# Unused products on TensorE in two waits, and an expert's first weights in two transfers

## The chip, the cores and the metric

The kernel runs on one core of a Trainium2 chip. The metric is device microseconds of one execution. The engines are PE (TensorE), DVE (VectorE), ACT (ScalarE), POOL (GpSimd) and SP (SyncE), which here only issues transfers.

## What is computed

Four sequences of 1024 tokens with 256 features go through a selective state-space layer and then through a feed-forward layer whose weights are those of one of eight experts, chosen for each sequence from its last token. Both are modulated by a small vector `c`. Everything is float32.

```python
mod = (silu(c) @ wmod).reshape(4, 6, 1, -1)
sa, ca, ga, sb, cb, gb = (mod[:, i] for i in range(6))
h = layernorm(x) * (1 + ca) + sa
# attn(h): layer norm, in_proj, causal conv + silu, x_proj, dt, scan over 1024 steps with 16 states, gate, out_proj
x = x + ga * attn(h)
h = layernorm(x) * (1 + cb) + sb
# ffn(h): pick expert e by the last token; gelu(h @ W1[e] + b1[e]) @ W2[e] + b2[e], then Wo
x = x + gb * ffn(h)
```

## The kernel before

Each engine has its own instruction stream, written out by hand, and the streams meet at semaphores. The 4096 tokens are cut into eight sections of 512. A section's scan takes 16 slots, one for each state; in a slot ACT writes the decay `pA`, POOL writes the input `h`, DVE scans (L937) and adds into `y` (L947), and PE transposes `h` (L1155). All other work is laid between these steps by tables of positions. The work has three parts:

- **The head** (about the first 62 us) prepares section 0 before any scan can run. PE first multiplies `c` by the modulation weights `wm` (L1397, L1406), then waits for the normalised tokens `hn`, which come from DVE, POOL and ACT. It then transposes them (`hnT`, L1218), ACT copies the result out of PSUM (L720), and PE does the input projection (`in2`, `in3`, `in0`, `in1`: L1228), the convolution (`conv0`, `conv1`: L1241) and the projections `dr`, `dt` and `bc` (L1259, L1278). From `bc` come rows that SP writes to DRAM and reads back spread over the partitions as `b_bc` (L427); POOL's first product (L559) needs them. DVE does the other half of the convolution (L1009, L1012) and afterwards the modulation vectors (from L1107 on), and then the first steps of `delta` (L1018).
- **The scan**, 128 slots, with the feed-forward work of earlier pieces (256 tokens each) among them. `load_expert(b)` on SP fetches the expert's `w_1`, `b1_c`, `w_2` and `b2_c` for sequence b (L483 to L487) once for each of the four sequences.
- **The tail**, an order written out by hand (`TAIL`), after the last scan. It picks the expert of the last sequence, loads its weights and takes its four pieces through `up` (L1312), gelu, `down` (L1325) and `eout` (L1340, L1343). Piece (3, 3) comes first. PE's `up0` waits for `s_e1` to reach 32 for each sequence: `w_1` and `b1_c` add 16 each when they land.

The semaphore `s_sch` counts DVE's steps in choosing the expert, and `s_prow0` counts DVE's two reads of `pY` in the head. `pY` is a PSUM bank that the head uses for the first modulation product, the scan for section outputs, and the tail for the expert's logits.

## Time and profile before

| | us |
|---|---|
| median of 3 runs | 1186.96 |
| lowest and highest of them | 1183.93, 1189.75 |
| the profiled execution, its own time | 1193.61 |
| its span in the trace | 1191.8 |

All times within the kernel are microseconds from the start of that span. A float32 matmul stands in the trace as two records of PE, so a row "x8" is four of the program's matmuls. The granted clock (PEclk) is a share of TensorE's full clock: 1.00 is 2.4 GHz and 0.50 is 1.2 GHz.

### The profile page before, as it was taken

The numbers are of one execution on the slowest core, as the hardware profiler recorded it, in microseconds if no ns is written. First come the engines' busy times: TensorE is split into PE (matmuls) and PEld (weight loads), VectorE is DVE, ScalarE is ACT, GpSimd is POOL, SyncE is SP. The second block draws the span as 40 slices with busy tenths as digits, with TensorE's granted clock in tenths as the row PEclk, the third lists the DMA queues.
The fourth block names the chain that finished last, engine by engine and source line by source line (L and its number), as shares of the span: only waits on it lengthen the run. The fifth ranks groups of instructions, "written<-read, shape, count | busy, mean of one in ns | idle before, by whom it ended". The sixth has DMA issues, their size and how long they took to land.

```text
span 1191.8 us, 13992 instructions
## 1 busy us (share of the span) xinstructions
PE 938.1 (79%) x4280; PEld 633.2 (53%) x4280; DVE 1016.5 (85%) x1306; ACT 719.2 (60%) x1161; POOL 925.0 (78%) x578
## 2 busy tenths in 40 slices
PE   4957677788669787978889786978888887657778
PEld 1335335544455466645665465636665466545666
DVE  2578979999899999999989989999989799879710
ACT  1435667457646677468666776568666866457342
POOL 5078889997998799878988799878988798669200
PEclk9977878797879898989899898989899899779889
DMA  5022301211115312320134202321133212311011
GB/s 149 16 71 73 100 24 45 96 64 45 45 58 162 101 54 71 124 71 24 54 125 145 82 32 78 117 71 39 58 114 106 82 58 88 131 55 33 4 45 36
DMA packets 64827, 87.79 MB, mean 74 GB/s; under 512 B 15722, under 2 KB 52590, under 8 KB 63726
## 3 DMA queue, kind: packets, MB, share of 16 engines
q1 hardware_dynamic: 61570, 86.89, 22.9%
q8 instruction: 35, 0.57, 0.2%
q10 hardware_dynamic: 3184, 0.02, 0.2%
q14 instruction: 38, 0.31, 0.1%
HBM read 70.80 MB, written 16.09 MB: 73 GB/s over the span
## 4 chain that ended last, share of the span: by engine, by line
PE 39%; DVE 19%; issue 18%; ACT 12%; POOL 10%; DMA 1%; ACTq 1%; DVEq 0%; POOLq 0%; SPq 0%
DVE h L937 8%; DVE y L947 7%; PE pH L1155 7%; PE pp L1259 5%; POOL h L559 5%; PE pp L1228 4%; PE pq L1325 3%; PE pq L1367 3%; PE pq L1312 2%; ACT pA L673 2%; PE pY L1163 2%; PE pp L1241 2%; PE pA L1312 1%; POOL z L568 1%; ACT L666 1%
## 5 line engine op out<-in xcount | busy, mean ns | idle before, releaser
L559 POOL TENSOR_TENSOR h<-du,b_bc 128x1024 f32<-128x1024 f32 x256 | 604.2, 2370 | 97.6 <-PE pH L1155 49.4
L673 ACT ACTIVATE pA<-delta,A_c 128x512 f32<-128x512 f32 x512 | 350.8, 692 | 223.1 <-DVE h L937 222.1
L1155 PE MATMUL pH<-ident,h 128*128 128x128 f32 x1536 | 262.1, 300 | 128.9 <-DVE y L947 88.1
L937 DVE TENSOR_TENSOR_SCAN h<-pA,carry,h 128x512 f32<-128x512 f32 x256 | 321.8, 1273 | 12.8 <-ACT pA L673 12.6
L937 DVE TENSOR_TENSOR_SCAN h<-pA,h 128x512 f32<-128x512 f32 x256 | 307.2, 1213 | 26.5 <-ACT pA L673 24.0
L1155 PEld LDWEIGHTS pH<-ident,h 128*128 128x128 f32 x1536 | 195.9, 153 | 220.8 <-DVE y L947 121.2
L947 DVE SCALAR_TENSOR_TENSOR y<-pH,C_t,y 128x512 f32<-128x512 f32 x384 | 281.1, 732 | 36.8 <-PE pH L1155 36.2
L568 POOL TENSOR_TENSOR z<-h,c_bc 128x512 f32<-128x512 f32 x128 | 163.4, 1276 | 48.7 <-DVE h L937 48.7
L1228 PE MATMUL pp<-hnT,w_in 128*128 128x512 f32 x248 | 124.7, 614 | 7.1 <-ACT y L808 3.6
L1241 PE MATMUL pp<-xpre,diag_w 128*128 128x512 f32 x224 | 108.5, 594 | 0.0
L1163 PEld LDWEIGHTS pY<-ident,z 128*128 128x128 f32 x512 | 69.7, 154 | 41.7 <-issue 29.4
L1163 PE MATMUL pY<-ident,z 128*128 128x128 f32 x512 | 85.9, 295 | 4.6 <-POOL z L568 4.6
L1259 PE MATMUL pp<-xs,w_x 128*128 128x512 f32 (+1 forms) x120 | 72.9, 753 | 19.6 <-ACT xs L763 19.6
L1312 PE MATMUL pq<-h2T,w 128*128 128x256 f32 x192 | 58.3, 432 | 8.9 <-issue 4.7
L1325 PE MATMUL pq<-g,w 128*128 128x256 f32 x192 | 57.1, 434 | 3.7 <-ACT g L825 3.7
L1228 PEld LDWEIGHTS pp<-hnT,w_in 128*128 128x128 f32 x248 | 42.7, 198 | 31.9 <-issue 22.6
L1259 PEld LDWEIGHTS pp<-xs,w_x 128*128 128x128 f32 (+1 forms) x120 | 23.0, 209 | 55.6 <-issue 54.0
L1367 PE MATMUL pq<-w_out,yg_c 128*128 128x256 f32 x176 | 46.5, 393 | 5.2 <-DVE x L1064 3.7
L1312 PEld LDWEIGHTS pq<-h2T,w 128*128 128x128 f32 x192 | 37.8, 214 | 21.5 <-ACT h2T L853 7.3
L1241 PEld LDWEIGHTS pp<-xpre,diag_w 128*128 128x128 f32 x224 | 37.3, 190 | 20.0 <-issue 19.7
L1367 PEld LDWEIGHTS pq<-w_out,yg_c 128*128 128x128 f32 x176 | 33.4, 196 | 23.4 <-issue 20.6
L738 ACT COPY sres<-pp 128x512 f32<-128x512 f32 x32 | 18.7, 585 | 44.8 <-PE pp L1228 44.6
(210 smaller groups left out, 1205.2 us busy)
## 6 DMA issues: line engine op xcount, KB each, us to landing
b_bc<-brow_d SPq DMA_DIRECT2D x64, 512.0 KB, 3.7
c_bc<-crow_d SPq DMA_DIRECT2D x64, 128.0 KB, 4.1
yg_d<-yg_s SPq DMA_DIRECT2D x7, 1024.0 KB, 4.9
yg_c<-yg_d SPq DMA_DIRECT2D x12, 512.0 KB, 5.7
w<-in_L_ffn_W SPq DMA_DIRECT2D x8, 512.0 KB, 4.0
x_t<-in_L_attn_x SPq DMA_DIRECT2D x7, 512.0 KB, 4.4
hx_d<-x_t SPq DMA_DIRECT2D x7, 512.0 KB, 2.9
hx_c<-hx_d SPq DMA_DIRECT2D x12, 256.0 KB, 5.6
```

What stands on the lines that cost most here:

```text
L559: gp.tensor_tensor(h[:, i % HB, two, :], du[:, S % 2, two, :], b_bc[:, i // 2 % 2, i % 2:i % 2 + 1, :].to_broadcast((P, 2, TL)), ALU.mult) ...
L568: gp.tensor_tensor(z[:, j % ZB, :, :], h[:, j % HB, :, LA * P:], c_bc[:, j // 2 % 2, j % 2:j % 2 + 1, :].to_broadcast((P, KI, P)), ALU.mul ...
L673: nc.scalar.activation(exp_place(i, dt), delta[:, S % 2, dt, :], ACT.Exp, scale=A_c[:, dt, n:n + 1]).then_inc(s_dA, 1)
L937: nc.vector.tensor_tensor_scan(h[:, i % HB, dt, :], exp_place(i, dt), h[:, i % HB, dt, :], first, ALU.mult, ALU.add).then_inc(s_scan, 1)
L947: nc.vector.scalar_tensor_tensor(y[:, S % 2, lt, :], pH[(NV * j + lt) % 2][:, :], C_t[:, S % 2, lt, n:n + 1], y[:, S % 2, lt, :], ALU.mult ...
L1155: last = nc.tensor.transpose(pH[(NV * j + lt) % 2][:, dt * P:(dt + 1) * P], h[:, j % HB, dt, lt * P:(lt + 1) * P], ident[:, :])
L1163: last = nc.tensor.matmul(pY[:, dt * P:(dt + 1) * P], z[:, j % ZB, dt, :], ident[:, :], start=False, stop=(j % NS == NS - 1), is_transpose ...
L1228: last = nc.tensor.matmul(bank_of(k, name)[:, :], w_in[:, kd, part + kk * P:part + (kk + 1) * P], hnT[:, kd, :], start=(kd == 0), stop=(kd ...
L1241: last = nc.tensor.matmul(bank_of(k, name)[:, :], diag_w[:, kk, tap, :], xpre[:, kk, tap:tap + TL], start=(tap == 0), stop=(tap == KC - 1))
L1259: last = nc.tensor.matmul(bank_of(k, name)[0:rows, :], w_x[:, kk, cols], xs[:, kk, :], start=(kk == 0), stop=(kk == KI - 1))
L1312: last = nc.tensor.matmul(bk(step[:3])[:, (kk % 2) * CH:(kk % 2 + 1) * CH], w_1[:, kd, kk * P:(kk + 1) * P], w.h2T[:, kd, :], start=(kd == ...
L1367: last = nc.tensor.matmul(bk("oproj")[:, j * D:(j + 1) * D], w.yg[:, kk, j * P:(j + 1) * P], w_out[:, w.par, kk, :], start=(kk == 0), stop ...
```

## The change

The program's PE stream gets a helper, `keep_warm`, that multiplies the identity by something already in SBUF and writes to `pY`; nobody reads the result. It is called with five products in the head, after the modulation products and a wait for DVE's two reads of `pY`, and with four in the tail, before `up0` of piece (3, 3). In `load_expert`, `w_1` is fetched in two halves of its columns. The first half and `b1_c` count on `s_e1` as before; the second half counts on a new semaphore `s_e1h`, for which PE waits before the third of the four column blocks. This holds for all four sequences.

```diff
--- before.py
+++ after.py
@@ -232,6 +232,7 @@
 
         s_x, s_prow, s_pch, s_pst, s_prs, s_hm, s_hn = (sem("s_x"), sem("s_prow"), sem("s_pch"), sem("s_pst"),
                                                         sem("s_prs"), sem("s_hm"), sem("s_hn"))
+        s_e1h = sem("s_e1h")
         s_nrm, s_yl, s_hl = sem("s_nrm"), sem("s_yl"), sem("s_hl")
         s_hxm, s_hx, s_hxd, s_move, s_pp, s_ppf = (sem("s_hxm"), sem("s_hx"), sem("s_hxd"), sem("s_move"), sem("s_pp"),
                                                    sem("s_ppf"))
@@ -480,8 +481,10 @@
                 sp.wait_ge(s_si, b + 1)
                 e = sp.value_load(sel_i[0:1, 0:1], min_val=0, max_val=NE - 1)
                 wait(sp, s_upo, 8 * b)
-                sp.dma_start(w_1[:, :, :], W1[ds(e, 1), :, :].rearrange("e (k p) f -> p (e k) f", p=P)).then_inc(s_e1, 16)
-                sp.dma_start(b1_c[:, :], b1[ds(e, 1), :].rearrange("e (k p) -> p (e k)", p=P)).then_inc(s_e1, 16)
+                for half, done in ((slice(0, F // 2), s_e1), (slice(F // 2, F), s_e1h)):
+                    sp.dma_start(w_1[:, :, half], W1[ds(e, 1), :, half].rearrange("e (k p) f -> p (e k) f", p=P)).then_inc(done, 16)
+                    if done is s_e1:
+                        sp.dma_start(b1_c[:, :], b1[ds(e, 1), :].rearrange("e (k p) -> p (e k)", p=P)).then_inc(s_e1, 16)
                 wait(sp, s_dno, 4 * b)
                 sp.dma_start(w_2[:, :, :], W2[ds(e, 1), :, :].rearrange("e (k p) f -> p (e k) f", p=P)).then_inc(s_e2, 16)
                 sp.dma_start(b2_c[:, :], b2[ds(e, 1), :].rearrange("e (k p) -> p (e k)", p=P)).then_inc(s_e2, 16)
@@ -1308,6 +1311,7 @@
                             pe.wait_ge(s_sch, 10 * b + 1)
                     if kk == 2:
                         pe.wait_ge(s_upo, 2 * m if tail else 2 * m + 1)
+                        pe.wait_ge(s_e1h, 16 * (b + 1))
                     for kd in range(KD):
                         last = nc.tensor.matmul(bk(step[:3])[:, (kk % 2) * CH:(kk % 2 + 1) * CH],
                                                 w_1[:, kd, kk * P:(kk + 1) * P], w.h2T[:, kd, :],
@@ -1391,6 +1395,11 @@
                     pe.wait_ge(s_nav, b + 1)
                     nc.tensor.matmul(bk("sel1")[0:1, 0:NE], nav[:, :], w_p2[:, :], start=True, stop=True).then_inc(s_s1, 1)
 
+            def keep_warm(src, n):
+
+                for _ in range(n):
+                    nc.tensor.matmul(pY[:, :], ident[:, :], src, start=True, stop=True)
+
             pe.wait_ge(s_cs, 1)
             pe.wait_ge(s_wm, 16)
             for kk in range(KD):
@@ -1406,6 +1415,8 @@
                             last = nc.tensor.matmul(mod_banks[i][0:NB, :], c_T[:, kk, :], wm[:, kk, i * 512:(i + 1) * 512],
                                                     start=(kk == 0), stop=(kk == KD - 1))
                         last.then_inc(s_mod, 1)
+                    pe.wait_ge(s_prow0, 2)
+                    keep_warm(wm[:, 0, 0:TL], 5)
                 for step, k in pre_steps(-1, pos):
                     pre(step, k)
             for i in range(SLOTS):
@@ -1419,6 +1430,9 @@
                 for p in range(4):
                     scan_part(i, p)
             for step, piece in TAIL:
+                if (step, piece) == ("up0", (NB - 1, 3)):
+                    pe.wait_ge(s_sch, 10 * (NB - 1) + 1)
+                    keep_warm(w_in[:, 0, 0:TL], 4)
                 post(step, piece, True)
```

In the order of PE's instructions, the head of the kernel before reads as follows (operation, output, the two operands, shape, count):

```order
L1397 MATMUL pY<-h,c_T 128x512 x2
L1406 MATMUL pA<-h,c_T 4x512 x4
L1406 MATMUL pq<-h,c_T 4x512 x2
L1218 MATMUL pp<-ident,hn 128x128 x8
L1228 MATMUL pH<-hnT,w_in 128x512 x4
```

The same place of the changed kernel:

```order
L1406 MATMUL pY<-h,c_T 128x512 x2
L1415 MATMUL pA<-h,c_T 4x512 x4
L1415 MATMUL pq<-h,c_T 4x512 x2
L1401 MATMUL pY<-h,ident 128x512 x5
L1221 MATMUL pp<-ident,hn 128x128 x8
L1231 MATMUL pH<-hnT,w_in 128x512 x4
```

Five products of 512 columns now stand between the modulation products and the transposes of `hn`; `wm` lies in the buffer named `h`. PE's order in the tail before, from the last `oproj` work to `up` of piece (3, 3) and the transposes that follow:

```order
L1340 MATMUL pp0<-w_o,h2T 128x256 x2
L1343 MATMUL pp0<-ident,r2T 128x128 x2
L1312 MATMUL pA0<-xpre,w_1 128x256 x4
L1312 MATMUL pA1<-xpre,w_1 128x256 x4
L1377 MATMUL pH1<-ident,xs 128x128 x4
```

And in the changed kernel:

```order
L1344 MATMUL pp0<-w_o,h2T 128x256 x2
L1347 MATMUL pp0<-ident,r2T 128x128 x2
L1401 MATMUL pY<-w_in,ident 128x512 x4
L1316 MATMUL pA0<-xpre,w_1 128x256 x4
L1316 MATMUL pA1<-xpre,w_1 128x256 x4
L1381 MATMUL pH1<-ident,xs 128x128 x4
```

Four products stand ahead of `up0`. On SP, the last `load_expert` before (ISA rows compute the address from the expert's number):

```order
L483 DMA w_1<-in_L0_ffn_W1 128x2x512
L484 ISA
L484 DMA b1_c<-in_L0_ffn_b1 128x4x1
L486 DMA w_2<-in_L0_ffn_W2 128x4x256
L487 ISA
```

And in the changed kernel:

```order
L485 DMA w_1<-in_L0_ffn_W1 128x2x256
L487 ISA
L487 DMA b1_c<-in_L0_ffn_b1 128x4x1
L485 ISA
L485 DMA w_1<-in_L0_ffn_W1 128x2x256
L489 DMA w_2<-in_L0_ffn_W2 128x4x256
```

The second half of `w_1` has moved behind `b1_c`, and the loads of `w_2` and `b2_c` are issued one transfer later.

## Rows read from the trace of the kernel before

**Rows 1.** The page's first part: busy time, share of the span, instructions.
```profile
PE 938.1 (79%) x4280; PEld 633.2 (53%) x4280; DVE 1016.5 (85%) x1306; ACT 719.2 (60%) x1161; POOL 925.0 (78%) x578
```

**Rows 2.** The chain that ended last, in the head: start, us, what.
```profile
25.65 1.98 PE pp L1218 x8
...
28.58 6.41 PE pH L1228 x8
34.99 3.43 PE pp L1228 x8
38.42 6.88 PE pH L1241 x16
...
57.65 4.41 DMA b_bc<-brow_d
```

**Rows 3.** Stretches: length, busy of PE, PEld, DVE, ACT, POOL, PEclk, DMA share, GB/s.
```profile
21.00:22.00 1.00, 0.52 (x2) 0.00 (x0) 0.77 (x7) 0.00 (x0) 0.18 (x2) 1.00 0.00 0
...
23.00:24.00 1.00, 0.00 (x0) 0.00 (x0) 0.00 (x0) 0.48 (x1) 0.92 (x3) 0.93 0.00 0
24.00:25.00 1.00, 0.00 (x0) 0.00 (x0) 0.00 (x0) 1.00 (x3) 1.00 (x3) 0.50 0.00 0
...
34.00:35.00 1.00, 1.00 (x4) 0.52 (x3) 0.96 (x2) 0.00 (x0) 0.00 (x0) 0.95 0.00 0
```

**Rows 4.** Instructions in order of time, head: start, length, operation, idle before.
```profile
19.64 1.88 PE L1406 MATMUL pq<-h,c_T 128*4 128x512 f32 x4
...
26.80 1.63 ACT L720 ACTIVATE hnT<-pp,nb_c,nw_c 128x512 f32<-128x512 f32 x2 [1.21 <-PE pp L1218]
...
51.57 0.75 DVE L1018 TENSOR_SCALAR delta<-pp,dtb_c 128x512 f32<-128x512 f32 x1 [4.54 <-ACT du L787]
```

**Rows 5.** The same view in the tail: four transposes and the ACT work behind them.
```profile
1132.95 0.66 PE L1377 MATMUL pH<-ident,xs 128*128 128x128 f32 x4 [0.41 <-DVE xs L1058]
...
1133.65 1.02 ACT L853 ACTIVATE xpre<-pH,post_col 128x256 f32<-128x256 f32 x2 [0.23 <-PE pH L1377]
```

**Rows 6.** The chain that ended last, in the tail.
```profile
1140.31 5.53 issue
1145.84 5.88 PE pA L1312 x16
...
1152.73 3.69 PE pA L1312 x16
```

**Rows 7.** Stretches of the tail, columns as in rows 3.
```profile
1143.00:1143.50 0.50, 0.00 (x0) 0.00 (x0) 0.50 (x2) 0.00 (x0) 0.13 (x1) 0.93 1.04 361
...
1150.00:1151.00 1.00, 1.00 (x6) 0.83 (x5) 0.00 (x0) 0.47 (x2) 0.00 (x0) 0.87 0.00 0
```

**Rows 8.** SP's issues in the tail: `w_1`, then `b1_c`.
```profile
1140.82 0.40 SPq L483 DMA_DIRECT2D w<-in_L_ffn_W  x1
1141.41 0.38 SPq L484 DMA_DIRECT2D b_c<-in_L_ffn_b  x1
```

**Rows 9.** Time to landing of these two, by line: L483, then L484.
```profile
DMA to landing us min/median/max: 3.2/3.2/3.2
...
DMA to landing us min/median/max: 4.3/4.3/4.3
```

**Rows 10.** POOL's waits over the whole span, the only one on a `b_bc` transfer.
```profile
POOL h L559 <- DMA b_bc<-brow_d: 31.8, 1, 31.8
```

**Rows 11.** PE in order of time at the scan's end, transposes alone.
```profile
1117.38 3.08 PE L1155 MATMUL pH<-ident,h 128*128 128x128 f32 x12 [1.06 <-DVE h L937]
1120.25 1.06 PE L1163 MATMUL pY<-ident,z 128*128 128x128 f32 x4
1121.10 2.56 PE L1188 MATMUL pp<-ident,y 128*128 128x128 f32 x12
```

**Rows 12.** Stretches there and in the head's last part, columns as in rows 3.
```profile
61.00:62.00 1.00, 1.00 (x9) 1.00 (x8) 1.00 (x2) 0.95 (x2) 0.00 (x0) 0.70 0.85 115
...
64.00:65.00 1.00, 0.71 (x4) 0.41 (x2) 0.00 (x0) 0.00 (x0) 1.00 (x1) 0.59 0.05 20
...
1122.00:1123.00 1.00, 1.00 (x5) 0.61 (x3) 0.69 (x1) 0.73 (x2) 0.00 (x0) 0.53 0.00 0
```

## The prediction, made before the changed kernel ran

> **What bounds the kernel now.** I read the page first. No engine is busy all the time; DVE comes nearest with 85% [rows 1]. That share is a mean over three parts, and the change touches two of them in which DVE is not the limit, so I went on to the chain that ended last, in the head and in the tail.
>
> In the head the chain is PE's for most of the time between 25.65 and 45.30: transposes of `hn`, then sixteen records of the input projection, then the convolution [rows 2]. The reader is to see that the first eight records of the projection take 6.41 us and the next eight 3.43 us, for the same shape. That is 0.80 against 0.43 us a record. The stretches say why: the granted clock falls from 1.00 to 0.50 at about 23.9, when PE has been idle since about 21.5, and comes back at about 34.1 (0.95 in 34 to 35) [rows 3]. The last modulation product ends at 21.52 [rows 4], the transposes start at 25.65. PE waited 4.1 us for `hn`, and paid for it afterwards.
>
> In the tail the chain shows 5.53 us of "issue" from 1140.31, in which PE waits for the last expert's first weights; then `up` of piece (3, 3) takes 5.88 us, and the same sixteen records of the next piece take 3.69 [rows 6]. Again the clock falls within the wait, at about 1143.4, and is back at about 1150.3 [rows 7].
>
> **The products in the head.** Five products are ten records. At full clock such a record takes 0.43 us [rows 2], so they take 4.3 us, from 21.4 or 21.5 to about 25.7. `hn` is ready at 25.65. I cost the products themselves at nothing, since the wait for `hn` covers them; without that cover they would cost their 4.3 us in full. What they bring is a PE that enters the transposes at full clock. Two parts of the path get shorter:
> - The transposes. At half clock ACT's copy of `hnT` starts at 26.80, 1.15 us after PE's start [rows 2, 4]. Four such transposes at full clock released ACT after 0.70 us [rows 5]. Saved: 0.4 us.
> - The projection. Its first eight records go from 6.25 us (28.58 to 34.83 by PE's own start times, 6.41 by the chain) to 3.43. Saved: 2.8 to 3.0, say 2.8.
>
> That is 3.2 us in the profiled execution. What comes next on the path has to follow, and here it does. The convolution is PE behind PE. DVE is in no hurry: before it forms `delta` it has been idle for 4.54 us [rows 4]. Its own work, the half convolution and the modulation vectors behind it, starts some 2.2 us sooner instead of 3.2 (it needs only the first two blocks of the projection, and then has 5.7 us of its own work for them), so its slack shrinks by 1.0 and stays at about 3.5. The rows for the scan go out as soon as PE and ACT have them, and POOL's one long wait of the span is the one for them, 31.8 us [rows 10]. So the scan starts sooner by the full amount, and everything after it is moved as a block.
>
> The 3.2 is one execution's. The clock's return is not tied to an instruction: here it came 5.5 us after the projection's start, and elsewhere a whole stretch at half clock was over in 3.4 us, from 61.3 to 64.8 [rows 12]. Work in a stretch at half clock loses half of its length. So the head's term lies between 1.7 (3.4 us at half clock, the transposes at full) and 3.2; I take 2.7.
>
> **The products in the tail.** Four products, eight records, 3.4 us, from 1140.2 to 1143.6. The wait for `s_sch` ahead of them is met by then, as it asks for the first step of a count that must be through before SP can issue the weights at 1140.82 [rows 8]. The weights come at about 1145.7, so there is 2 us of cover left. PE is idle for about 2 us instead of 5.5, and I expect the clock to stay: it fell after 2.4 us of idleness in the head and after 3.1 us here [rows 3, 7]. `up` of (3, 3) then costs 3.69 instead of 5.88, so 2.2 us less [rows 6]. Bounds: 1.7, by the shortest stretch at half clock as above, and 2.8, should the clock come back only after all of `up`. What follows is a chain of PE and ACT with no other input that is late: `w_2` is issued right behind and is needed only after the second `up`, which ended at 1156.4 [rows 6]. I take 2.2.
>
> **The two transfers.** In the tail `w_1` is issued at 1140.82 and lands 3.2 us later, at 1144.0; `b1_c` is issued at 1141.41 and lands 4.3 us later, at 1145.7, and PE starts at 1145.84 [rows 6, 8, 9]. So PE waits for the small transfer, not for the weights. Splitting the weights does not help `up0` by itself. It helps if `b1_c` is held up by the 512 KB ahead of it in the same queue. Then half of them are gone from its way: at the 361 GB/s of the trace [rows 7] 256 KB are 0.7 us. If `b1_c` is slow for its own sake, the gain is 0. I take 0.5, nearer the queue, since it landed last though small. The second half, issued at about 1142.0 behind it (0.6 us an issue [rows 8]), is needed only when the first eight records of `up` are done, 1.8 us after the start. It has to land by about 1147. Before, all of the same bytes had landed by 1145.7, and one more issue costs about 0.6 us, so 1146.3: hidden by 0.7 us. If it weren't, each us late costs one us.
>
> The Trainium skill ("DMA: Bandwidth & Descriptors", Bandwidth) asks for large transfers, since small ones run far below the peak rate. By that rule the halves would be slower together than the whole and this term would be nought or a small loss; the trace has no half to show it.
>
> In the scan the same edit adds three more issues of about 0.6 us to SP's queue, ahead of `b_bc` and `c_bc`. POOL never waits for a `b_bc` after the first [rows 10], so I cost it at 0; if that cover were gone it would be 3 times 0.6, 1.8 us.
>
> **The sum.** 2.7 + 2.2 + 0.5 = 5.4 us, between 3.4 (1.7 + 1.7 + 0) and 6.7 (3.2 + 2.8 + 0.7). Against the profiled execution's 1193.61 this gives 1188.2. That execution is 6.65 us above the median of the three other runs, all of which have both waits, so I take the difference from the median: 1186.96 - 5.4 = 1181.6. It is a gain of 0.45%, just inside the 0.5% (5.9 us) that a measurement of this kernel can tell from no change.
>
> **The rivals.**
> - *The scan keeps part of the head's gain.* DVE is busy 85% of the span [rows 1] and the scan has many meeting points, so a block moved by 2.7 us may come out moved by less. Against it: all engines start the scan from the same transfer. Half of the head's term lost gives 1186.96 - 4.05 = 1182.9. Chance 0.12.
> - *Transposes don't count as work for the clock.* Then from the products' end at 25.7 to the projection at 28.2 PE would look idle for 2.5 us, about what made it fall before. The head would keep the transposes' 0.4 and lose the rest if the clock fell there: 0.4 + 2.2 + 0.5 = 3.1, so 1183.9. Against it: from 1117.38 to past 1122.9 PE did nothing but transposes, and the clock rose from 0.50 to 1.00 at about 1122.9 (0.53 in 1122 to 1123) [rows 11, 12]. Chance 0.05. It is a rule of the Trainium skill ("TensorE: Matmul & The Clock Gate", Part 4: PE-mode transpose) that the full clock doesn't engage in transpose mode. By that rule this rival would be the forecast; this trace disagrees with it, with the 28 records of [rows 11].
> - *The products outlast the wait*, and the kernel is slower than before. They fit with nothing to spare in the head. If the clock came up only during the transposes, the twelve records of the modulation would take 0.80 us each instead of 0.43 (both from [rows 2]) and end 4.4 us later, at 25.9, and the ten of the products would take 8.0 and end at 33.9. The transposes would start 8.2 us late, and the full clock behind them gives back 3.2: head +5.0, with the tail's 2.7 less 2.3 in all, 1189.3. It is a loss from 5.9 us (3.2 + 2.7) of lateness on. Against it: PE was at full clock at the end of the modulation products (1.00 in 21 to 22, and 1.88 us for their last four records) [rows 3, 4]. Chance 0.04.
> - *The change does nothing for the clock,* because products with the identity might not count as work: then 1186.96 - 0.5 = 1186.5. Against it again the transposes, which also use the identity [rows 11]. Chance 0.05.
>
> The forecast, with both parts at work, has 0.74.
>
> **How the numbers follow.** The forecast's own values run from 1186.96 - 6.7 = 1180.3 to 1183.6; the runs of the kernel before spread by 5.8 us, so the two medians may each be off by one or two, which makes 1178 to 1186. The rivals at 1182.9 and 1183.9 lie inside it; those at 1186.5 and 1189.3 are outside. Faster by over 0.5% needs 1181.0 or less: from the forecast (0.74) a little over half of it, as the measurement may add to it, 0.40, and 0.02 from the others. Slower by over 0.5% is 0.04, the far rival and mishaps. The rest is 0.54.
>
> **What would show it.** In the head: ten extra records ending at 25.5 to 25.9, the granted clock at 1.00 from 21 to 40, ACT's copy of `hnT` 0.7 us after the transposes start, the projection's first eight records in 3.4 us, and the first `b_bc` issued at about 54.4 instead of 57.65. In the tail: eight records ending near 3.4 us after the last `eout`, no fall of the clock, `up` in 3.7 us, and `b1_c` landing 3.6 to 4.3 us after its issue, last before `up0` starts. The scan as long as before within a us or two. It would be wrong if the clock falls in the remaining wait, if `up1` waits for the second half, if the transposes start after 26.5, or if the scan takes back what the head gave.

## The result, and the profile after

The changed kernel took 1176.16 us (median of 6 runs, 1175.2 to 1181.55), the kernel before, beside it on the same chip, 1187.15 (6 runs). The ratio is 0.991 (0.989 to 0.994). I had forecast 1181.6, with a range of 1178 to 1186, so the time lies below the range. The profiled execution took 1175.2 us, with a span of 1173.4.

The page's first part and its PEclk line, after. The busy times are as before [rows 1]; less waiting made the gain.

```profile
PE 935.6 (80%) x4298; PEld 632.6 (54%) x4298; DVE 1017.1 (87%) x1306; ACT 719.8 (61%) x1161; POOL 925.2 (79%) x578
...
PEclk9978878898879898989999898989899898968899
```

**The head.** The chain that ended last, after (start, us, what). It answers to [rows 2].

```profile
21.16 4.49 PE pY L1401 x10
...
26.37 0.46 ACT hnT L723
...
27.96 3.67 PE pH L1231 x8
31.63 3.43 PE pp L1231 x8
35.06 6.88 PE pH L1244 x16
...
54.31 4.61 DMA b_bc<-brow_d
```

Stretches of the same part (columns as in rows 3), and instructions in order of time (start, length, operation, idle before), after:

```profile
24.00:25.00 1.00, 1.00 (x3) 0.38 (x2) 0.00 (x0) 1.00 (x3) 1.00 (x3) 1.00 0.00 0
...
34.00:35.00 1.00, 1.00 (x4) 0.48 (x3) 0.96 (x2) 0.00 (x0) 0.00 (x0) 1.00 0.00 0
```

```profile
25.67 1.09 PE L1221 MATMUL pp<-ident,hn 128*128 128x128 f32 x8
26.37 1.45 ACT L723 ACTIVATE hnT<-pp,nb_c,nw_c 128x512 f32<-128x512 f32 x2 [0.75 <-PE pp L1221]
...
48.21 0.75 DVE L1021 TENSOR_SCALAR delta<-pp,dtb_c 128x512 f32<-128x512 f32 x1 [3.60 <-ACT du L790]
```

The clock stays at 1.00 where it was 0.50 [rows 3]. The projection's first eight records take 3.67 us, not 6.41, and the first `b_bc` is issued at 54.31, not 57.65: 3.3 us sooner. POOL's one wait for it is shorter by as much (31.8 before [rows 10]):

```profile
POOL h L562 <- DMA b_bc<-brow_d: 28.6, 1, 28.6
```

**The tail.** The chain after, which answers to [rows 6], then SP's issues and the landings of `w_1`'s halves (L485) and of `b1_c` (L487), which answer to [rows 8, 9], then the remaining wait as a stretch [rows 7].

```profile
1125.74 3.44 PE pY L1401 x8
1129.17 0.82 issue
1129.99 3.71 PE pA L1316 x16
...
1134.71 3.69 PE pA L1316 x16
```

```profile
1126.26 0.40 SPq L485 DMA_DIRECT2D w<-in_L_ffn_W  x1
1126.88 0.38 SPq L487 DMA_DIRECT2D b_c<-in_L_ffn_b  x1
1127.77 0.37 SPq L485 DMA_DIRECT2D w<-in_L_ffn_W  x1
```

```profile
DMA to landing us min/median/max: 2.6/2.9/3.2
...
DMA to landing us min/median/max: 3.0/3.0/3.0
```

```profile
1129.50:1130.00 0.50, 0.01 (x1) 0.04 (x1) 0.00 (x0) 0.00 (x0) 0.00 (x0) 1.00 0.60 168
```

PE's wait is 0.82 us behind the products, not 5.53, and the clock stays. `up` takes 3.71 us, not 5.88. `b1_c` lands 3.0 us after its issue, not 4.3, and `up0` starts 3.7 us after the issue of `w_1`, not 5.0. That is 2.2 and 1.3, 3.5 us.

**What the two waits don't explain.** Head and tail together are 6.8 us; the two profiled spans differ by 18.4. From the first issue of `b_bc` to the last the kernel before took 1023.3 us and the changed one 1011.8. The scan has no unused product in it, so those 11.5 us had to be looked into. Most experiments below are about them.

### The profile page after: what moved, and what is told of

Its sections match the earlier page's. It is cut to its first block, busy times and chain, and to the rows that moved or that the text cites. A ratio compares the mean times of both kernels' runs of the same rounds, so it can differ in the third digit from the quotient of the medians.

```text
span 1173.4 us, 14056 instructions
## 1 busy us (share of the span) xinstructions
PE 935.6 (80%) x4298; PEld 632.6 (54%) x4298; DVE 1017.1 (87%) x1306; ACT 719.8 (61%) x1161; POOL 925.2 (79%) x578
## 4 chain that ended last, share of the span: by engine, by line
PE 40%; issue 17%; DVE 17%; POOL 12%; ACT 12%; ACTq 1%; DMA 1%; DVEq 0%; POOLq 0%; SPq 0%
DVE h L940 8%; DVE y L950 6%; PE pH L1158 6%; PE pp L1262 6%; POOL h L562 6%; PE pp L1231 4%; PE pq L1329 4%; PE pq L1371 2%; PE pq L1316 2%; ACT pA L676 2%; PE pY L1166 2%; PE pp L1244 2%; POOL z L571 2%; POOL delta L604 1%; PE pA L1316 1%
## 5 line engine op out<-in xcount | busy, mean ns | idle before, releaser
L1158 PE MATMUL pH<-ident,h 128*128 128x128 f32 x1536 | 256.5, 296 | 123.7 <-DVE y L950 84.3
L940 DVE TENSOR_TENSOR_SCAN h<-pA,carry,h 128x512 f32<-128x512 f32 x256 | 321.9, 1273 | 10.9 <-ACT pA L676 10.3
L1158 PEld LDWEIGHTS pH<-ident,h 128*128 128x128 f32 x1536 | 193.2, 151 | 211.3 <-DVE y L950 114.2
L1329 PE MATMUL pq<-g,w 128*128 128x256 f32 x192 | 59.6, 450 | 4.0 <-ACT g L828 4.0
L1316 PEld LDWEIGHTS pq<-h2T,w 128*128 128x128 f32 x192 | 37.3, 211 | 21.2 <-ACT h2T L856 7.4
L1329 PEld LDWEIGHTS pq<-g,w 128*128 128x128 f32 x192 | 39.3, 221 | 14.3 <-ACT g L828 9.3
```

What stands on the lines that cost most here:

```text
L940: nc.vector.tensor_tensor_scan(h[:, i % HB, dt, :], exp_place(i, dt), h[:, i % HB, dt, :], first, ALU.mult, ALU.add).then_inc(s_scan, 1)
L1158: last = nc.tensor.transpose(pH[(NV * j + lt) % 2][:, dt * P:(dt + 1) * P], h[:, j % HB, dt, lt * P:(lt + 1) * P], ident[:, :])
L1316: last = nc.tensor.matmul(bk(step[:3])[:, (kk % 2) * CH:(kk % 2 + 1) * CH], w_1[:, kd, kk * P:(kk + 1) * P], w.h2T[:, kd, :], start=(kd == ...
L1329: last = nc.tensor.matmul(bk("down")[:, kd * CH:(kd + 1) * CH], w_2[:, kk, kd * P:(kd + 1) * P], w.g[:, kk, :], start=(kk == 0), stop=(kk ...
```

## The experiments

In all, the kernel before ran 139 times, 6 beside the result and 133 beside these experiments. Its times stand in two groups with little between them: a short one of 59 runs under 1185.5 us with a mean of 1182.0, and a long one of 80 above, with a mean of 1188.5; only 5 lie from 1184 to 1186. The mean of all is 1185.7. Ratios below are to the before runs of the same chip. Diffs are against the changed kernel unless said.

**The parts alone.** Four kernels, each with part of the change.

*The split alone.*

```diff
-                    pe.wait_ge(s_prow0, 2)
-                    keep_warm(wm[:, 0, 0:TL], 5)
...
-                if (step, piece) == ("up0", (NB - 1, 3)):
-                    pe.wait_ge(s_sch, 10 * (NB - 1) + 1)
-                    keep_warm(w_in[:, 0, 0:TL], 4)
```

> The kernel before with w_1 in two halves on either side of b1_c, and no unused products. Theory A (the prediction's terms are right in kind, and the scan's shorter time in the profile of the changed kernel is one execution's clock pattern): the split is worth what b1_c gains in the tail, 1.3 us as the two traces show it (landing 3.0 instead of 4.3 us after its issue), and nothing in the scan: 1185.5 to 1186.5, ratio about 0.999. Theory B (the split is what shortened the scan, because b1_c also lands 1.4 us sooner there, 2.5 instead of 3.9, and PE holds the scan's transposes behind up0 until it does): 1.3 in the tail and 3 to 5 in the scan, 1181 to 1183, ratio 0.9955.

1183.19 us (12 runs, 1177.5 to 1189.4), ratio 0.997 (0.994 to 1.000), mean 1182.9. That is 3.1 below the mean of the before runs beside it, give or take 2.6, so the runs can't tell theory A's 1.3 from theory B's 4 to 6. The traces can: this one's tail is 2.6 us shorter (table below). Its scan is the longer of two lengths, which both come with the split and without it (shown further down). Theory B fell, and theory A had the tail's gain too small, since the clock gives some back too.

*The head's products alone* (one transfer of `w_1`, no products in the tail).

```diff
-                if (step, piece) == ("up0", (NB - 1, 3)):
-                    pe.wait_ge(s_sch, 10 * (NB - 1) + 1)
-                    keep_warm(w_in[:, 0, 0:TL], 4)
...
+                sp.dma_start(w_1[:, :, :], W1[ds(e, 1), :, :].rearrange("e (k p) f -> p (e k) f", p=P)).then_inc(s_e1, 16)
+                sp.dma_start(b1_c[:, :], b1[ds(e, 1), :].rearrange("e (k p) -> p (e k)", p=P)).then_inc(s_e1, 16)
```

> The kernel before with the five unused products of the head alone. Theory A: 2.7 to 3.3 us less, ratio 0.9975, and the scan as long as before. Theory C (the head's change also shortens the scan, for it moves the scan against whatever decides when TensorE's clock falls and rises): 6 to 8 us less, ratio 0.994.

1181.42 us (12 runs, 1178.9 to 1187.8), ratio 0.997 (0.994 to 0.999), mean 1182.6, 3.4 below the before runs beside it, give or take 2.0. First `b_bc` at 54.01.

*The tail's products alone,* against the kernel before:

```diff
+                if (step, piece) == ("up0", (NB - 1, 3)):
+                    pe.wait_ge(s_sch, 10 * (NB - 1) + 1)
+                    keep_warm(w_in[:, 0, 0:TL], 4)
```

> The kernel before with the four unused products of the tail alone. All theories: up of piece (3, 3) in 3.7 instead of 5.9 us, 2.2 us less, ratio 0.998; the stretch before the tail can't change, as nothing of it is touched. If the time falls by more than 3 us, the difference of the kernels' code or the chip's state between runs is what moves the scan, not an edit.

1182.82 us (12 runs, 1178.3 to 1189.9), ratio 0.997 (0.995 to 1.000), mean 1183.7, 2.3 below before, give or take 2.9. What these products do is read from the traces below.

*All nine products without the split,* run twice (the loads as in the head-only kernel):

> The changed kernel without the split: both sets of products, one transfer of w_1 as before. Theory A: 5 to 5.5 us less than before, ratio 0.9955. Theory B: the same 5 to 5.5, and the missing 5 are the split's. Theory C: 9 to 10 us less, ratio 0.992.

1181.02 us (12 runs), ratio 0.997 (0.994 to 0.999).

> The changed kernel without the split, in more runs. Theory D with the tails of the traces (b1_c 1.1 us later at up0 than with the split): mean 1.1 us above that of the changed kernel, about 1179. Theory B (the split shortens the scan as well): mean 4 us or more above it, 1182, as in the twelve runs of e4.

1180.13 us (12 runs), ratio 0.997 (0.995 to 1.000). Together 24 runs, mean 1181.7. Beside the before runs of their own chips the two sets are 3.8 and 3.7 us faster, where 5 to 5.5 had been expected. The changed kernel's mean over 30 runs (with the two repeats below) is 1178.4, so the split is worth 3.3 us, give or take 2.0, by the runs.

That is much more than `b1_c`'s 1.3 us, and the traces say why. PE in order of time in the tail, for the tail-only kernel, where the clock fell behind the products:

```profile
1136.88 3.60 PE L1397 MATMUL pY<-w_in,ident 128*128 128x512 f32 x8
1142.62 5.38 PE L1312 MATMUL pA<-xpre,w 128*128 128x256 f32 x16 [2.14 <-issue]
```

Its stretches (the third column from the end is PEclk):

```profile
1142.00:1143.00 1.00, 0.38 (x2) 0.39 (x3) 0.00 (x0) 0.00 (x0) 0.00 (x0) 1.00 1.03 328
...
1144.00:1145.00 1.00, 1.00 (x4) 0.82 (x3) 0.00 (x0) 0.00 (x0) 0.00 (x0) 0.50 0.08 26
```

The reader is to see that four products don't fill the wait while `b1_c` still lands late: 1.9 to 2.1 us stay idle, and `up` takes 5.38. The traces together, from the first issue for the last expert to the end of `up` of piece (3, 3):

| | idle before `up0` | issue to `up0` | `up` | sum |
|---|---|---|---|---|
| before | 5.53 | 5.02 | 5.87 | 10.9 |
| split alone | 3.59 | 3.08 | 5.26 | 8.3 |
| products, no split, first run | 1.88 | 4.81 | 3.69 | 8.5 |
| the same, second run | 2.08 | 5.00 | 5.38 | 10.4 |
| tail's products alone | 2.14 | 5.07 | 5.38 | 10.5 |
| changed | 0.82 | 3.73 | 3.69 | 7.4 |
| changed, third run | 0.28 | 3.20 | 3.69 | 6.9 |

So the tail's products by themselves gave 0.4 or 0.5 in two traces of three, and their full 2.4 in one. With the split the clock stayed in each trace with the tail's products. The mean sum of these three without the split is 9.8; with it, over all ten traces that have these products, it is 7.2 (6.7 to 7.9): 2.6 us, which agrees with the runs' 3.3.

**Is `b1_c` late for its queue?** One transfer of `w_1`, behind `b1_c`:

```diff
+                sp.dma_start(b1_c[:, :], b1[ds(e, 1), :].rearrange("e (k p) -> p (e k)", p=P)).then_inc(s_e1, 16)
+                sp.dma_start(w_1[:, :, :], W1[ds(e, 1), :, :].rearrange("e (k p) f -> p (e k) f", p=P)).then_inc(s_e1, 16)
```

> The changed kernel with one transfer of w_1 again, but b1_c issued ahead of it instead of behind it. If b1_c was late because of the bytes ahead of it, it now lands 2 to 2.5 us after its issue, w_1 becomes the last to land, 3.2 us after its own issue and 3.8 after the first, and PE starts up0 of (3, 3) at the same time as in the changed kernel (3.7 us after the first issue): same time as the changed kernel within 0.3 us in the tail. If b1_c is slow for its own sake, it lands 3.9 to 4.3 us after its issue, as before, and up0 starts 4.0 to 4.4 us after the first issue.

1181.68 us (12 runs), ratio 0.997 (0.995 to 1.000), mean 1181.4. Landings over its four sequences, `b1_c` (L483), then `w_1` (L484):

```profile
DMA to landing us min/median/max: 2.1/2.1/2.2
...
DMA to landing us min/median/max: 3.8/4.0/4.2
```

Alone at the front `b1_c` takes 2.1 us, not 4.3: the queue held it. But then the 512 KB land last, 4.2 us after an issue that is itself 0.6 us later. `up0` starts 4.9 us after the first issue, PE idles 1.98 us, the clock falls and `up` takes 5.38. Before, `up0` started 5.0 us after the first issue, and 4.8 to 5.1 in the six other traces with one transfer ahead of `b1_c`, so order alone wins nothing that stands out. With the halves it is 3.0 to 3.7 in all twelve traces that have them.

**Fewer or more records.** The same products as transposes, run once, and ten instead of five in the head:

```diff
-                    nc.tensor.matmul(pY[:, :], ident[:, :], src, start=True, stop=True)
+                    for dt in range(KI):
+                        nc.tensor.transpose(pY[:, dt * P:(dt + 1) * P], src[:, dt * P:(dt + 1) * P], ident[:, :])
```

> The changed kernel with transposes in place of the products: four of 128 columns for each product of 512, so as many columns, in both places. By the trace of the scan's end transposes count as work for the clock: no fall in the head up to 50 and none in the tail, head and tail as long as in the changed kernel. By the rival, that transpose mode does not count: the clock falls at 23 to 27 and returns at 31 to 35, falls again in the wait of the tail, and both stretches are as long as before the change (projection's first eight records 5 to 6.4 us, up of (3, 3) 5 to 5.9 us).

1181.9 us. A transpose is one record, so these are only half as long as the products. PE in order of time, in the head and in the tail:

```profile
21.09 2.40 PE L1402 MATMUL pY<-ident,h 128*128 128x128 f32 x20
25.18 1.09 PE L1221 MATMUL pp<-ident,hn 128*128 128x128 f32 x8 [1.68 <-ACT hn L713]
27.46 5.16 PE L1231 MATMUL pH<-hnT,w_in 128*128 128x512 f32 x8 [1.19 <-ACT hnT L723]
...
1132.87 1.91 PE L1402 MATMUL pY<-ident,w_in 128*128 128x128 f32 x16
1136.69 3.69 PE L1316 MATMUL pA<-xpre,w 128*128 128x256 f32 x16 [1.90 <-issue]
```

Stretches of the head and of the tail (the third column from the end is PEclk):

```profile
27.00:28.00 1.00, 0.54 (x1) 0.50 (x2) 0.00 (x0) 0.32 (x1) 1.00 (x3) 0.52 0.00 0
...
1133.00:1134.00 1.00, 1.00 (x12) 1.00 (x11) 0.97 (x3) 0.00 (x0) 0.00 (x0) 1.00 0.00 0
```

In the head the transposes left 1.68 and 1.19 us idle, the clock fell at 27.0 and was back at 30.5, and the projection took 5.16. That is as the rival had it, but it would also come of the shorter cover, so this half decides nothing. In the tail the rival's fall didn't come: with nothing but transposes on PE from 1132.9 to 1134.8 the clock stayed at 1.00. If they didn't count, PE would look idle for 3.8 us there, and it fell with 3.59 idle in the kernel with the split alone.

```diff
-                    keep_warm(wm[:, 0, 0:TL], 5)
+                    keep_warm(wm[:, 0, 0:TL], 10)
```

> The changed kernel with ten unused products in the head instead of five. If the wait for hn is what hides them, and they are full-clock records of 0.43 us, ten more records start the transposes 4.3 us later, at 29.9 to 30.0, and the first b_bc is issued 4.3 us later, at about 58.6, 1 us later than in the kernel before: the gain of the head is gone. If something else than PE sets the head, less than 4.3 of it shows.

1178.9 us, one run. The transposes start at 29.76, 4.1 us later than with five, and the first `b_bc` goes out at 58.33, 4.0 later: each us of lateness costs one.

> The changed kernel with ten products in the head, in repeated runs. In its one trace the transposes started 4.1 us later than with five and the projection still ran at full clock. Theory D: 4.1 us longer than the changed kernel as a mean (1178 over 18 runs), so 1182, in two groups of runs near 1179.5 and 1186. Theory E (the head's change shortens the scan in nearly every run): below 1180.

1179.59 us (12 runs, 1177.8 to 1180.9), ratio 0.996 (0.994 to 0.998). Its mean is 4.0 above the changed kernel's short group (1175.5, below), and it has no run of the long one, where theory D had two groups and a mean of 1182. Its trace also shows the second half of `w_1` late once. PE's order in its tail:

```profile
1135.02 1.97 PE L1316 MATMUL pA<-xpre,w 128*128 128x256 f32 x8 [0.21 <-issue]
1137.46 1.97 PE L1316 MATMUL pA<-xpre,w 128*128 128x256 f32 x8 [0.48 <-DMA w<-in_L_ffn_W]
```

**Seven products** in the head, the same edit with 7:

> The changed kernel with seven products in the head instead of five. The head is 1.3 to 1.7 us longer. If the moment at which the scan starts decides the share of long runs, the share is other than with five (13 of 30) and with ten (0 of 13). If ten products gave one group by chance, about 40% of the runs are long again: two groups near 1177 and 1183.5, mean 1180.

1178.45 us (12 runs), ratio 0.994 (0.992 to 0.996); eleven runs from 1176.2 to 1179.9 and one at 1186.4. In its trace the modulation was done 1.5 us sooner, so the transposes started at 25.72 and the trace lost nothing; the eleven runs' mean, 1178.0, is 2.5 above the changed kernel's short group.

**The changed kernel twice more,** no edit, to see whether its scan is always the short one.

> The changed kernel once more, in more runs. Theory D (the length of the scan depends on where TensorE's clock happens to fall and rise in it, which differs from run to run for every kernel, by 7 to 8 us between two groups of runs; the change itself brings only the head's and the tail's gain, 6 to 7 us in all, and the first six runs of it were mostly of the short kind): the runs fall into two groups, near 1175.5 and near 1182, about half in each, mean 6 to 8 us below that of before, ratio about 0.994. Theory E (the change shortens the scan too, in nearly every run): at least 10 of 12 runs below 1178, ratio 0.991 or less.

1176.54 us (12 runs, 1174.3 to 1184.4), ratio 0.993 (0.991 to 0.996).

> The changed kernel in twelve more runs, beside e11 on the same chip. Theory D: half to two thirds of the runs below 1178, the rest 1180 to 1185, mean 1178 to 1179. Theory E: nearly all below 1178.

1181.12 us (12 runs, 1174.0 to 1184.1), ratio 0.996 (0.993 to 0.999). The theory that the change always gives the short scan fell here. Its 30 runs are 17 from 1174.0 to 1177.0 (mean 1175.5) and 13 from 1180.6 to 1184.4 (mean 1182.2). Both groups lie 6.3 to 6.5 us under those of the kernel before (1182.0 and 1188.5). The 6 runs of the result held five of the low group.

**Where the two groups part.** The times between DVE's gates of the eight sections (us) show it:

| | 1 | 2 | 3 | 4 | 5 | 6 | 7 | 8 |
|---|---|---|---|---|---|---|---|---|
| changed, short | 149.9 | 121.6 | 127.4 | 129.7 | 131.3 | 131.1 | 131.6 | 122.7 |
| no split, second run, long | 149.7 | 124.1 | 127.8 | 132.1 | 132.7 | 131.1 | 131.5 | 122.7 |

Nine traces have the short row in columns 2 to 8, to 0.3 us, and four the long one. (The profiled executions of before and of the tail-only kernel are of longer kinds, 1056.5 and 1053.6 in sum against 1045 to 1048 and 1052 to 1053. The trace of the tail-only kernel, a long run of 1189.9 us, has its second section as short as the short row (121.6) and loses its time later, so the place shown next is not the only source of long runs. The head-only kernel's trace lies between the rows, with 123.1 in the second section alone.) In the long row the first 2.5 us are lost at one place of the second section: in its 15th slot PE waits for POOL's `z`. PE in order of time in the long trace, then its stretches, then DVE, which waits for PE twice:

```profile
310.31 1.12 PE L1163 MATMUL pY<-ident,z 128*128 128x128 f32 x4 [3.28 <-POOL z L568]
311.21 1.06 PE L1155 MATMUL pH<-ident,h 128*128 128x128 f32 x4
312.07 3.62 PE L1228 MATMUL pp<-hnT,w_in 128*128 128x512 f32 x4
```

```profile
290.00:295.00 5.00, 3.40 (x15) 1.64 (x13) 5.00 (x7) 3.30 (x7) 5.00 (x6) 0.80 0.00 0
295.00:300.00 5.00, 3.54 (x30) 3.35 (x31) 5.00 (x6) 4.59 (x8) 4.92 (x5) 1.00 0.02 3
...
312.00:317.00 5.00, 5.00 (x15) 2.60 (x14) 2.60 (x3) 1.27 (x3) 5.00 (x4) 0.61 0.00 0
```

```profile
312.31 0.75 DVE L947 SCALAR_TENSOR_TENSOR y<-pH,C_t,y 128x512 f32<-128x512 f32 x1 [1.68 <-PE pH L1155]
...
316.34 0.75 DVE L947 SCALAR_TENSOR_TENSOR y<-pH,C_t,y 128x512 f32<-128x512 f32 x1 [2.09 <-PE pH L1155]
```

The same in a short trace, the changed kernel's third run:

```profile
310.71 0.66 PE L1166 MATMUL pY<-ident,z 128*128 128x128 f32 x4 [2.61 <-POOL z L571]
```

```profile
290.00:295.00 5.00, 1.89 (x12) 1.12 (x11) 5.00 (x6) 3.30 (x6) 5.00 (x3) 1.00 0.00 0
295.00:300.00 5.00, 4.30 (x24) 3.79 (x23) 5.00 (x6) 4.59 (x7) 4.92 (x7) 0.60 0.01 3
...
312.00:317.00 5.00, 4.53 (x20) 2.38 (x18) 3.77 (x5) 3.44 (x7) 5.00 (x4) 1.00 0.00 0
```

```profile
311.85 0.75 DVE L950 SCALAR_TENSOR_TENSOR y<-pH,C_t,y 128x512 f32<-128x512 f32 x1 [0.79 <-PE pH L1158]
```

The long trace is at full clock from 295 to 300, gets to the wait sooner, waits 3.28 us and loses the clock in it. What stands right behind is dense, and DVE waits for it. The short trace came back to full clock sooner, had its next fall at 296, where DVE was never idle, and met the `z` with a wait of 2.61 and the clock up. Both spend time at half clock; in the short trace it costs nothing. In before and in the four traces of the long row the wait was 3.2 or 3.3 us and the clock fell 1.2 us before its end; in the twelve without added products there whose second section was short, the wait was 2.5 to 2.7 and it didn't. (In the head-only trace the wait was 3.21 and the clock fell 0.6 after its end, for half as long.) The length of a wait alone doesn't decide: in the tail it fell behind 1.98 us of idle time.

**A test of that place.** Three unused products ahead of that `z`, after a wait for DVE's reads of `pH`, on the changed kernel and on the kernel before:

```diff
+                if (S, n, p) == (1, 14, 0):
+                    pe.wait_ge(s_yv, NV * (i - 1) - 1)
+                    for _ in range(3):
+                        nc.tensor.matmul(pH[(NV * (i - 1)) % 2][:, :], ident[:, :], w_in[:, 0, 0:TL], start=True, stop=True)
```

> The changed kernel with three more unused products ahead of turn_z in the fifteenth slot of section 1, where PE waits for POOL. Theory H (the long group comes from the clock's fall in this wait): the long group (13 of 30 runs, 1180.6 to 1184.4) goes or nearly goes, 10 or more of the 12 runs lie at 1173 to 1179, mean 1176. Rival I (the fall there is a mark of the long runs and not their cause, the same delay arises at the next place): groups as before, mean 1178.4.

1175.97 us (6 runs), ratio 0.991 (0.988 to 0.993). All six lie from 1174.6 to 1177.0; with 13 long ones in 30 without the products, chance alone gives that about one time in twenty. Its profiled execution came up to the place as the long ones do: the clock was down at 292 and up from 296 to 300. These are its stretches, then PE's order at the place:

```profile
292.00:293.00 1.00, 1.00 (x3) 0.42 (x3) 1.00 (x2) 0.61 (x1) 1.00 (x1) 0.50 0.00 0
...
296.00:297.00 1.00, 1.00 (x10) 0.78 (x9) 1.00 (x2) 1.00 (x2) 1.00 (x3) 1.00 0.00 0
...
307.00:312.00 5.00, 4.29 (x14) 1.78 (x13) 4.91 (x6) 2.66 (x4) 5.00 (x4) 1.00 0.00 1
312.00:317.00 5.00, 5.00 (x23) 2.69 (x21) 3.05 (x4) 2.56 (x5) 5.00 (x3) 1.00 0.00 0
```

```profile
308.14 2.74 PE L1204 MATMUL pH<-w_in,ident 128*128 128x512 f32 x6
311.60 0.66 PE L1166 MATMUL pY<-ident,z 128*128 128x128 f32 x4 [0.71 <-POOL z L571]
```

The wait is 0.71, the clock stays, the section takes 121.5 us and all later ones are the short row. This execution came to the place as the long ones do and left it as a short one.

> The kernel before with the same three products and nothing else of the change. Theory H: the long group (69 of 122 runs, 1186 to 1190.7) goes, 10 or more of 12 runs lie at 1180 to 1185, mean 1182, 3.5 below before. Rival I: two groups, mean 1185.5. If the kernel before has a second place of this kind, as its traces show in their last section (125.2 against 122.7 us), a part of the runs stays about 2 to 4 us above the short group.

1182.32 us (12 runs), ratio 0.998 (0.996 to 1.000). Ten runs lie from 1180.5 to 1183.4 and two at 1186.2 and 1187.7; the kernel before without them has 59 of 139 in that group. By chance alone ten of twelve come less than one time in a hundred. So a fill at this place takes most of the long runs away. What was not tried is the same three products at another place of the section.

**The scan kept warm.** If clock falls in the scan cost time, products there should bring more. 56 of them, in the second and the last slot of each section from the third on, and in the third section also in its first and third:

```diff
+                light = (j + 1) // NS >= 2 and (j + 1) < SLOTS and ((j + 1) % NS in (1, NS - 1) or (j + 1) // NS == 2 and (j + 1) % NS in (0, 2))
+                if light:
+                    wait(pe, s_yv, NV * j + lt - 1)
+                    for _ in range(2 if lt == 0 else 1):
+                        nc.tensor.matmul(pH[(NV * j + lt) % 2][:, :], ident[:, :], w_in[:, 0, 0:TL], start=True, stop=True)
```

> The changed kernel with 56 more unused products in the scan: from section 2 on, four of 512 columns in the second and the last slot of each section (in section 2 also in the first and the third), where PE has little else to do and the traces show the clock fall; they go to a bank of pH before its transposes. Theory D (runs of the same kernel differ by 7 to 8 us because the clock falls at these places and comes back only after the dense slots behind them have begun): the stretches at half clock there go, the first-to-last b_bc time of the scan, 1012 to 1023 us in the ten traces so far, becomes 1008 to 1012, and the runs spread by less than 4 us instead of 10; median 1172 to 1175. Rival F (the clock in the scan costs nothing, as DVE sets its pace, and the spread has another cause): the spread stays, and the products cost up to 56 x 0.43 = 24 us where they stand in DVE's way, median 1180 to 1195.

1170.31 us (6 runs), ratio 0.990 (0.987 to 0.993), lower than theory D had it.

> The fastest kernel so far once more: the changed kernel with 56 more products at the light slots of the scan. Theory D: as in e9, mean about 1171, ratio to before 0.988, most runs between 1168 and 1173. If its six runs were a lucky draw from two groups, a second group near 1177 appears with a third of the runs or more.

1169.2 us (6 runs), ratio 0.986 (0.984 to 0.989). Eleven of these 12 runs lie from 1167.9 to 1171.7, one at 1176.1, so the whole spread is 8.2 where less than 4 was expected. Their mean clock is 0.918, against 0.892 over the 30 runs of the changed kernel. It is the fastest version, faster than both kernels. On the kernel before:

> The kernel before with the 56 products at the light slots of the scan and nothing else of the change. Theory D: the group near 1189 goes, and the runs lie at 1175 to 1181 (the short group's 1182 less the 3 to 4 us that e9's scan is shorter than the shortest seen), mean about 1178, 8 below before. Rival F (the groups come from the head, where the clock falls in the kernel before): two groups stay, 6 to 7 us apart, and the mean falls by 4 us at most.

1181.13 us (12 runs), ratio 0.996 (0.993 to 0.998): five runs from 1174.7 to 1177.5 and seven from 1181.1 to 1183.5. Both groups are some 6 to 7 us below before's, but there are still two: I had expected one. None of these products stands at the place in the second section. With the products of the third section alone (`light = (j + 1) in (NS * 2, NS * 2 + 1, NS * 2 + 2, NS * 3 - 1)`):

> The changed kernel with the additional products in section 2 alone (its first, second, third and last slot). The long runs' traces take 71.6 to 73.1 us from the 18th to the 22nd b_bc transfer, the short ones 69.1 to 70.8, and 75.8 to 76.4 against 73.2 to 73.7 from the 34th to the 38th. If the group is decided in section 2, the long group shrinks or goes, mean 1175 to 1176. If each section is decided by itself, about 2 us of the long group's 6.5 go, and the mean falls by 1 us, to 1177.5.

1178.84 us (12 runs), ratio 0.995 (0.993 to 0.997), mean 1179.4: nothing gained, so the theory that the third section decides fell too. The gain of the 56 lies behind it: columns 5 to 8 read 130.1, 129.7, 129.3 and 122.0 with them and 131.3, 131.1, 131.6 and 122.7 without, 5.6 us together.

## Why the prediction was wrong, step by step

**The step that failed** is "I take the difference from the median", with "The scan as long as before" behind it, and the range's "the two medians may each be off by one or two". The scan has two common lengths, 6 to 7 us apart. The median of before stands in its long group (1187.2, with 80 of 139 runs there). The first six runs of the changed kernel held five of its short group. So the measured 11.0 us are 6.3 to 6.5 by the change, and the rest is which group each median fell into. By means, 1185.7 against 1178.4, the change is worth 7.3 us, since 17 of 30 runs were short against 59 of 139; that this share itself rose is not shown (by chance alone a share as high comes about one time in ten). I had three runs of before and a profile 6.65 us above their median, and I put the profile down as an outlier instead of asking what in it was longer. With two groups 6 us apart on either side, no single median could be priced to 0.5%.

**The head: 2.7 forecast, 3.3 measured** in the two profiled executions. The mechanism was right: products from 21.2 to 25.7, clock at 1.00, `hnT` released after 0.7 us, eight records in 3.67 (forecast 3.4), the first `b_bc` at 54.3 (forecast 54.4), DVE's slack 3.60 (forecast 3.5). I had shaved the trace's 3.2 to 2.7 for a clock that might come back sooner, and in two of the five traces without head products it did: from the first transpose to the first `b_bc` they took 31.1 and 31.2 us, the three others about 32, and all traces with five products 28.6 but one (30.3, where the transfer ahead of `b_bc` landed 1.7 us later). So the term is 2.5 to 3.6, 3.1 in the mean.

**The tail's products: 2.2 forecast, and 2.2 measured, but not on their own.** "There is 2 us of cover left ... I expect the clock to stay" was wrong without the split: with 1.98, 2.08 and 2.14 us idle it fell, with 1.88 it stayed. I had read the falls as needing 2.4 us [rows 3]. Alone, the products won 0.4 or 0.5 in two of three traces. They won 2.2 in the changed kernel, where `b1_c`'s earlier landing cut the idle time to 0.3 to 0.8.

**The split: 0.5 forecast, 1.3 to 1.8 measured** at `up0`, and on top of it what it saves of the clock. The cause I named was right: the queue held `b1_c` back (2.1 us to landing when ahead; 4.1 to 4.4 behind 512 KB; behind 256 KB 3.0 in the first trace and 2.3 to 3.0 in all, where I had expected 3.6 to 4.3). The bound was wrong: I took the bytes at their mean rate, 0.7 us, but taking half of them away won 1.1 us or more, up to 2.1. Why the second 256 KB cost `b1_c` more than the first is open. The Trainium skill ("DMA: Bandwidth & Descriptors", Bandwidth) asks for large transfers, and by it the term would have been nought or a loss; here the halves landed 2.6 and 3.2 us after their issues and the whole 3.2, so halving cost something in rate and won it back in when `up0` could start. "Hidden by 0.7 us" for the second half was too much: in two traces with four products and the split (ten products in the head, and three at one place) PE waited 0.48 and 0.85 us for it.

**The rivals.** *The scan keeps part of the head's gain:* no, both groups moved by the whole of head and tail. *Transposes don't count:* the tail of the transposes kernel speaks against it again (1.00 from 1132.9 through 1134.8, and `up` at 3.69), its head for neither side. The Trainium skill ("TensorE: Matmul & The Clock Gate", Part 4: PE-mode transpose) has the full clock not engage in that mode; two traces here disagree with it, the stronger being before's, where the clock rose with 28 transposes alone on PE [rows 11, 12]. *The products outlast the wait:* they didn't with five, and with ten the price was as worked out, one us each (4.1 late, 4.0 later at `b_bc`). *The change does nothing for the clock:* no.

**What stays open.** Why ten products in the head gave no long run in 13 and seven gave one in 12, where five gave 13 in 30. They shift the scan's start against the moments at which the clock falls and rises, and that is argued, not shown. The 56 products, none of them at the place in the second section, also left only one run of 12 above the rest on the changed kernel, though two groups on the kernel before. So on the changed kernel several edits that add products took the long runs away, and it is the kernel before, with 10 short runs of 12, and the trace with the three products that speak for the one place. Nor was it tried what makes the clock come back sooner or later at 290, where the two kinds part.

## What to carry to other kernels

Before a change of under 1% is priced, look at the single run times: with two clumps, price against each, since a median of few runs is a coin toss between them. A wait in front of dense PE work can cost twice, once as itself and once as the clock behind it; fill it with unused products, and count what stays idle, not what was filled. In this kernel such a fill was worth most where a wait of 3 us was followed by work another engine waits for. Where DVE was never idle, a stretch at half clock cost nothing.

## What the runs showed of the hardware

- Runs of one kernel stood in two groups 6 to 7 us apart, and the granted clock at one place told most of their traces apart. A wait of 3.28 us ahead of one set of four transposes went with a fall of the clock and 2.5 us lost at once, and 6 to 7 in the end; with 2.61 it stayed. In the tail 1.98 us idle lost it.
- A small transfer queued behind a large one lands late: 2 KB in 2.1 us when issued first, 2.3 to 3.0 behind 256 KB, 4.1 to 4.4 behind 512 KB. At the 361 GB/s of the trace 512 KB are 1.5 us, so behind them it lost more than their share.
- 56 products nobody reads raised the mean clock from 0.892 to 0.918 and took 5.4 us off the time (mean 1170.1 of 12 runs against the short group's 1175.5), though PE had more to do.
